# Perceiver layer on one core: the first context prepared among the last self group's masks, query items copied by ScalarE, three sums added by GpSimd

**Profiler page.** How to read it: one execution, slowest core, us unless ns; L and a number is a source line. 1 busy time by engine, 2 the same in 40 slices (tenths; PEclk the granted TensorE clock), 3 DMA queues, 4 the chain that set the end, 5 groups by cost and what they waited for, 6 DMA issues and landing times. The chain is left out here.

```text
span 1565.3 us, 26244 instructions
## 1 busy us (share of the span) xinstructions
PE 1406.5 (90%) x10361; PEld 677.9 (43%) x10361; DVE 1061.7 (68%) x2090; ACT 729.7 (47%) x871; POOL 564.0 (36%) x453
## 2 busy tenths in 40 slices
PE   4688885799999999999999999999999877889887
PEld 3355663233333333333333333333333444566656
DVE  8679997676766666666666666666665047778684
ACT  1446552354455555555555555555554331233424
POOL 5113326243654344344344344344342022323120
PEclk9999997799999999999999999999999988899999
DMA  7000000301111121121121121121120000000000
GB/s 131 1 1 1 0 22 1 98 19 46 29 52 45 30 52 45 30 52 46 29 52 45 30 52 45 30 52 45 30 52 8 22 7 7 1 7 8 8 1 14
DMA packets 75780, 48.84 MB, mean 31 GB/s; under 512 B 39432, under 2 KB 66704, under 8 KB 75664
## 3 DMA queue, kind: packets, MB, share of 16 engines
q1 hardware_dynamic: 73776, 47.23, 12.3%
q10 hardware_dynamic: 1888, 0.01, 0.1%
HBM read 30.04 MB, written 1.18 MB: 20 GB/s over the span
## 5 line engine op out<-in xcount | busy, mean ns | idle before, releaser
L1446 ACT ACTIVATE cross_expd<-banks 128x1024 f32<-128x1024 f32 x384 | 390.0, 1023 | 398.6 <-PE banks L1512 396.9
L1512 PE MATMUL banks<-ahead_q,ahead_ctx_T 64*128 64x512 f16 x3072 | 393.2, 378 | 4.1 <-DMA ahead_q<-ahead_max_rows 1.8
L1529 PE MATMUL banks<-cross_expd,keys 128*64 128x512 f32 (+1 forms) x1664 | 392.5, 602 | 4.9 <-ACT cross_expd L1446 0.3
L1116 DVE TENSOR_REDUCE ahead_part_max<-banks 128x1 f32<-128x512 f32 x256 | 174.9, 683 | 193.9 <-PE banks L1063 192.6
L1512 PEld LDWEIGHTS banks<-ahead_q,ahead_ctx_T 64*128 64x128 f16 x3072 | 147.9, 94 | 151.8 <-DMA ahead_q<-ahead_max_rows 27.4
L1529 PEld LDWEIGHTS banks<-cross_expd,keys 128*64 128x64 f32 (+1 forms) x1664 | 109.7, 136 | 190.7 <-issue 167.3
L1117 DVE TENSOR_REDUCE ahead_part_max<-banks 128x1 f32<-128x512 f32 x256 | 174.2, 680 | 0.0
L967 POOL TENSOR_TENSOR keys<-keys,context_mean 128x832 f32<-128x832 f32 x32 | 50.6, 1580 | 340.1 <-DVE context_mean L1000 294.5
L1063 PE MATMUL banks<-ahead_ctx_T,ahead_q 64*128 64x512 f16 (+1 forms) x1024 | 151.0, 331 | 9.9 <-DVE ahead_part_max L1117 5.8
L976 POOL TENSOR_TENSOR context_rstd<-context_var,minus_half 128x13 f32<-128x13 f32 x32 | 77.7, 2428 | 168.7 <-DVE context_var L1006 168.7
L1120 DVE TENSOR_REDUCE ahead_part_max<-banks 128x2 f32<-128x512 f32 x128 | 88.1, 688 | 60.6 <-PE banks L1063 58.3
(11 more groups left out here) (265 smaller groups left out, 1947.4 us busy)
## 6 DMA issues: line engine op xcount, KB each, us to landing
ahead_q<-keys SPq DMA_DIRECT2D x120, 128.0 KB, 2.4
keys<-in_ctx SPq DMA_DIRECT2D x32, 384.0 KB
keys<-inverse_rows SPq DMA_DIRECT2D x64, 128.0 KB, 2.9
prep_x<-in_x SPq DMA_DIRECT2D x4, 256.0 KB, 4.8
li_a<-in_L_xattn_a_li_w SPq DMA_DIRECT2D x4, 256.0 KB, 4.2
ahead_q<-ahead_max_rows SPq DMA_DIRECT2D x64, 2.0 KB
attended<-in_L_ffn_expert_w SPq DMA_DIRECT2D x1, 1024.0 KB, 6.8
inverse_den<-attended SPq DMA_DIRECT2D x64, 2.0 KB, 2.0
```

The source lines that it names most:

```text
L1116: reduce(part_max[:, k, 0:1], bank, AX.X, ALU.max).then_inc(done, 1)
L1446: act.activation(expd[:, e:e + 2, 512 * (j % 2):512 * (j % 2) + 512], two, ACT.Exp, scale=SCORE_SCALE / QUERY_SCALE).then_inc(exp_done, 1)
L1512: last = nc.tensor.matmul(ps[:, SCORE + 2 * k + r, :], ctx_T[rows, slot_of(i), at:at + P], q[rows, slot_of(i), 512 * half:512 * half + 512 ...
L1529: last = nc.tensor.matmul(ps[CY * half:CY * half + CY, SUM, :], ctx_n[0:m, slot_of(i), j, :], expd[0:m, k, 512 * half:512 * half + 512], s ...
```

**Old kernel.**

- median of 3 runs: 1567.75 us (1567.18 to 1575.2)
- profiled execution: 1568.17 us, its span 1565.3 us
- busy, share of the span: PE 90%, VectorE (DVE) 68%, ScalarE (ACT) 47%, GpSimd (POOL) 36%
- mean granted TensorE clock: 0.975
- 120 to 240 us: busy of 120 us: PE 102.2, DVE 111.8, ACT 60.8, POOL 38.8
- 240 to 255 us: busy of 15 us: PE 1.7, DVE 10.4, ACT 1.0, POOL 11.6

**Computes.**

```python
xn = _ln(x, lnx_g, lnx_b); yn = _ln(y, lny_g, lny_b)
q = jnp.einsum('bsc,hcd->bhsd', xn, wq)
k = jnp.einsum('btc,hcd->bhtd', yn, wk)
v = jnp.einsum('btc,hcd->bhtd', yn, wv)
a = jax.nn.softmax(jnp.einsum('bhsd,bhtd->bhst', q, k) * D ** (-0.5), axis=-1)
if causal: a = a * mask                      # after the softmax
o = jnp.einsum('bhst,bhtd->bhsd', a, v)...   # H=16, D=32
x_out = x + o @ li1_w + li1_b
h = jax.nn.gelu(_ln(x_out, ln3_g, ln3_b) @ li2_w + li2_b, approximate=False)
return x_out + h @ li3_w + li3_b
...
x = _ln(xx, ln1_g, ln1_b)
x = x + _mha(x, x, a1..., causal=True)       # self attention: latent_self_attention
x = _ln(x, ln2_g, ln2_b)
return x + _mha(x, ee, a2..., causal=False)  # cross attention to the context
```

**Patch.** Five things are moved. The query items (0 to 3) are copied out of PSUM in one piece of 128 partitions by ScalarE, where ScalarE and VectorE had copied 64 partitions each; VectorE's semaphore now counts the key and value items alone. Three sums of 128x512 (the start of the new output with a bias, and two for the residual with a bias) go from VectorE to GpSimd. In the last pass the clearing and loading of the first contexts come ahead of the masks, and the first context's means, centring, variances and reciprocal square root lie between them; the square root is now a stage of its own ("root"). In the end part the feed-forward comes earlier among the maxima, the last normalisation (apply5) stands ahead of the rest of the maxima, and a one-column exponential ("table") on ScalarE follows the last gelu.

```diff
         QUERY, KEY, VALUE, ITEMS = 0, 4, 8, 12
+        SHARED = ITEMS - KEY
         TURN, SUMS = 7, 6
...
                     att2 probs3 item3 att3 item4 turnq item5 item6 item7 item8 item9 item10 item11"""
-        ON_DVE = """resid shift0 shift1 normalise0 shift2 normalise1 shift3 take4 normalise2 normalise3 moments4 item0 item1 apply4
-                    item2 item3 moments5 apply5 start moments3 item4 item5 item6 apply3 item7 item8 item9 item10 item11"""
-        ON_POOL = "mask0 mask1 mask2 mask3 power4 keep4 power5 power3"
+        ON_DVE = """shift0 shift1 normalise0 shift2 normalise1 shift3 take4 normalise2 normalise3 moments4 apply4 moments5 apply5
+                    moments3 item4 item5 item6 apply3 item7 item8 item9 item10 item11"""
+        ON_POOL = "resid mask0 mask1 mask2 mask3 power4 start keep4 power5 power3"
         BEFORE = ("turn3", "hid", "mlp", "resid", "take4", "moments4", "apply4", "keep4", "moments5", "apply5", "turnq", "power4", "power5")
...
                          att2 probs3 query3 att3 turned0 turned1 turnq"""
-        LAST_ON_DVE = """resid shift0 shift1 normalise0 shift2 normalise1 shift3 take4 normalise2 normalise3 means0 query0 moments4 query1
-                         apply4 query2 moments5 query3 variances0 apply5 start means1 moments3 turned0 turned1 variances1 long0 apply3"""
-        LAST_ON_POOL = "mask0 mask1 clear mask2 mask3 power4 centre0 keep4 power5 scale0 split0 centre1 power3"
-        END_ON_PE = """long0 long1 long2 turn3 long3 hid0 hid1 long4 hid2 long5 hid3 long6 long7 mlp next0 next1
+        LAST_ON_DVE = """shift0 shift1 normalise0 shift2 normalise1 shift3 means0 take4 normalise2 variances0 normalise3 moments4
+                         query0 query1 apply4 query2 moments5 query3 means1 apply5 moments3 turned0 turned1 long0 apply3"""
+        LAST_ON_POOL = "resid clear mask0 mask1 centre0 mask2 root0 mask3 power4 scale0 split0 start keep4 power5 centre1 power3"
+        END_ON_PE = """long0 long1 turn3 long2 hid0 hid1 long3 hid2 long4 hid3 long5 mlp long6 long7 next0 next1
                        short0 short2 short4 short6 rest0 rest1 rows turnq"""
-        END_ON_ACT = "turn3 hid0 hid1 hid2 hid3 long0 long1 long2 long3 long4 long5 long6 long7 next0 next1 turnq"
-        END_ON_DVE = """long1 resid long2 long3 long4 long5 long6 long7 take4 moments4 next0 next1 short0 short2 apply4 short4 moments5
-                        short6 rest0 rest1 rows apply5"""
-        END_ON_POOL = "scale1 split1 power4 keep4 power5"
+        END_ON_ACT = "turn3 hid0 hid1 hid2 hid3 table long0 long1 long2 long3 long4 long5 long6 long7 next0 next1 turnq"
+        END_ON_DVE = """long1 variances1 long2 long3 long4 long5 take4 moments4 long6 long7 next0 next1 short0 apply4 short2 moments5
+                        short4 short6 apply5 rest0 rest1 rows"""
+        END_ON_POOL = "resid root1 scale1 split1 power4 keep4 power5"
         AHEAD = ("query", "turned", "long", "next", "short", "rest", "rows")
...
             if n < KEY:
-                return [[(queries[S * h:S * h + S, n, :], ps[S * h:S * h + S, bank, :])] for h in range(2)]
+                return [[(queries[:, n, :], ps[:, bank, :])], []]
             if n < VALUE:
...
                             norms.on_pool(pool, x, 0, w["minus_half"])
+                        elif stage == "start":
+                            if not (isinstance(x, int) and x == 0):
+                                pool.wait_ge(x3_ready, x)
+                            pool.tensor_tensor(xo[:, :, :], w["x3"][:, bass.ds(x * GT, GT), :], wide_row(w, "L0_xattn_a1_li1_b"), ALU.add).then_inc(started, 1)
+                        elif stage == "resid":
+                            pool.wait_ge(n3_ready, x)
+                            pool.tensor_tensor(xo[:, :, :], xo[:, :, :], w["x3"][:, bass.ds((x - 1) * GT, GT), :], ALU.add).then_inc(residual, 1)
+                            pool.wait_ge(residual, x * 2 - 1)
+                            pool.tensor_tensor(xo[:, :, :], xo[:, :, :], wide_row(w, "L0_xattn_a1_li3_b"), ALU.add).then_inc(residual, 1)
                         elif stage == "clear":
                             pool.wait_ge(scored, GROUPS * pairs)
-                            pool.wait_ge(masked, x * pairs + 2)
+                            pool.wait_ge(residual, x * 2)
                             context.clear(pool)
...
                             context.centre(pool, p, p)
+                        elif stage == "root":
+                            context.root(pool, p)
                         elif stage == "scale":
...
-                            pool.wait_ge(x3_ready, x)
+                            if isinstance(x, int) and x == GROUPS:
+                                pool.wait_ge(x3_ready, x)
                             pool.tensor_copy(w["x3"][:, bass.ds((x - 1) * GT, GT), :], x3[:, :, :]).then_inc(x3_kept, 1)
...
+                            if p < KEY:
+                                continue
                             dve.wait_ge(items_filled, (x + 1) * ITEMS + (p + 1))
...
                             last.then_inc(items_by_dve, 1)
-                        elif stage == "start":
-                            tt(xo[:, :, :], x1(), wide_row(w, "L0_xattn_a1_li1_b"), ALU.add).then_inc(started, 1)
                         elif stage == "moments3":
...
                             norms.apply(dve, x, 0, n0, xo).then_inc(n3_ready, 1)
-                        elif stage == "resid":
-                            dve.wait_ge(n3_ready, x)
-                            tt(xo[:, :, :], xo[:, :, :], w["x3"][:, bass.ds(y * GT, GT), :], ALU.add).then_inc(residual, 1)
-                            dve.wait_ge(residual, y * 2 + 1)
-                            tt(xo[:, :, :], xo[:, :, :], wide_row(w, "L0_xattn_a1_li3_b"), ALU.add).then_inc(residual, 1)
                         elif stage == "take4":
...
                             act.activation(hid[:, p, :], ps[:, HID + p % 2, :], ACT.Gelu, bias=w["li2_b"]["a1"][:, p:p + 1]).then_inc(hid_ready, 1)
+                        elif stage == "table":
+                            act.activation(xnT[:, 0:1], w["ident"][:, 0:1], ACT.Exp)
                         elif stage == "turnq":
...
                                 pe.wait_ge(items_by_act, (x + 1) * ITEMS + (p - 3))
-                                pe.wait_ge(items_by_dve, (x + 1) * ITEMS + (p - 3))
+                            if p >= KEY + 4:
+                                pe.wait_ge(items_by_dve, (x + 1) * SHARED + (p - KEY - 3))
                             if p < VALUE:
...
                                 pe.wait_ge(items_by_act, x * ITEMS + ITEMS)
-                                pe.wait_ge(items_by_dve, x * ITEMS + ITEMS)
+                                pe.wait_ge(items_by_dve, x * SHARED + SHARED)
                             else:
...
         self.centre(pool, x, slot)
+        self.root(pool, x)
         self.scale(pool, x, slot)
...
+    def root(self, pool, x):
+        pool.wait_ge(self.var_ready, x + 1)
+        pool.tensor_tensor(self.rstd[:, :], self.var[:, :], self.w["minus_half"][:, 0:TJ], ALU.pow).then_inc(self.pool_steps, 1)
     def scale(self, pool, x, slot):
...
         n = self.n[:, slot, :, :]
-        pool.wait_ge(self.var_ready, x + 1)
-        pool.tensor_tensor(self.rstd[:, :], self.var[:, :], self.w["minus_half"][:, 0:TJ], ALU.pow).then_inc(self.pool_steps, 1)
         pool.wait_ge(self.pool_steps, base + 1)
...
             dve.wait_ge(self.copied, (0 if kind == "turn" else 2) + k + 1)
+            if k == 0:
+                dve.wait_ge(self.done, n)
             dve.sem_inc(self.done, 1)
```

**Predicted.** VectorE was taken to pace the self passes, with a chain over GpSimd ending the last one. Gains of 3.7 + 2.5 + 3 + 0.5 = 9.7 us, rounded down to 9, gave 1558.8 us, range 1551.5 to 1564.5.

**After the run.** Run time stayed within half a per cent, down by 0.33%.

The changed kernel takes 1565.02 us (median of 11 runs, 1560.99 to 1570.94), the kernel before 1569.55 us (median of 11 runs beside them). The ratio is 0.9967, 95% interval 0.9955 to 0.9979: faster by 5.2 us, between 3.3 and 7.1 us. Single runs of one kernel lie up to 10 us apart, so the stages are compared in the profiled executions; the one of after has a span of 1564.2 us at a mean granted clock of 0.971.

A forecast was written before the change was run, and what follows sets the result against it.

The forecast's parts named there:

- the end part: Behind the self passes: the feed-forward wait changes place more than it goes; with the sums gone, 0.5 us gained.
- the first group's keys: Ahead of the first self pass: VectorE starts on the key copies sooner, an estimated gain of 2.5 us.
- The two passes in the loop: Repeated self passes: two query copies and the first sum leave VectorE's path, 1.85 us a pass, 3.7 us for two.
- two of the four query copies were all but hidden: Repeated self passes: the first two copies lie under GpSimd's reciprocal square root, so moving them gives nothing.
- The last pass: Last self pass: waits of 13.09 and 5.31 us go, most is given back; first maxima start 3 us earlier.
- stalls of VectorE beside wide GpSimd work: Last self pass: VectorE's operations between SBUF tiles stand still during GpSimd's wide work; four small ones took 3.69 us.
- what follows would only start earlier: Cross attention and the tail, 1,270 us: not touched by the change, so they should only start earlier.

**Why the prediction missed.**

The prediction was 1558.8 us, 9 us below the kernel before (1567.75 us in the three runs known then, 1569.55 us in eleven) and with a range of 1551.5 to 1564.5; measured were 1565.02 us and a gain of 5.2 us (3.3 to 7.1). The direction was right, and the size was not. Two terms of the sum failed: the end part, forecast as a gain of 0.5 us, lost 3.8 us, and the first group's keys, forecast to give 2.5 us, gave 0.1 us with the first pass taken in. The main cause of the measured gain is the load taken off VectorE in the self passes (the copies of the query projections given to ScalarE, three sums given to GpSimd): with only that part of the change the kernel took 0.9973 of the time before (0.9962 to 0.9984), 4.2 us less.

- The two passes in the loop were to give 3.7 us. They gave 3.9 us (48.06 to 46.10 us each). The reading was right that two of the four query copies were all but hidden under GpSimd's square root of 1.01 us, so that only some 2 of the 4.7 us taken off VectorE per pass (four copies, 1.30 us for each two, and three sums of 0.69 us) lay on the path. Two of the sums stood ahead of the next pass's first row maximum, where VectorE waits for score products in any case: 0.68 us before, 2.05 us after. Where the copies stood, VectorE now waits 1.14 and 1.48 us for GpSimd.
- VectorE was to start sooner on the first group's keys, for 2.5 us. This step failed. Before the change VectorE already waited for TensorE ahead of each of the four query copies. Timeline of the kernel before:

```profile
49.13 0.69 DVE L670 COPY self_queries<-banks 64x512 f32<-64x512 f32 x1 [9.09 <-PE banks L791]
50.84 0.69 DVE L670 COPY self_queries<-banks 64x512 f32<-64x512 f32 x1 [1.01 <-PE banks L791]
52.54 0.69 DVE L670 COPY self_queries<-banks 64x512 f32<-64x512 f32 x1 [1.01 <-PE banks L791]
```

  A copy of 0.69 us behind a product that comes every 1.7 us sets no pace; the load was summed, and the idle time beside it not read. The stretch up to the first row maximum did get 0.97 us shorter, since TensorE's products sped up from one every 1.7 us to one every 0.86 us one item earlier, and the first pass got 0.90 us longer. Neither is all the change's doing. A kernel that kept the old code in both and differed only later also had the faster products one item earlier and took 18.90 us for that stretch, against 19.49 us before and 18.52 us after, so at most 0.4 us are left for the change. The same kernel took 48.45 us for the first pass, against 47.20 us before, at a granted clock of 0.56 in place of 0.66 in the ten microseconds from 74 us. That the clock is the reason is read from the windows and was not tested.
- The last pass, where the first context's preparation was moved ahead among the masks, was to give 3 us, with most of the 13.09 us of TensorE's wait given back to stalls of VectorE beside wide GpSimd work. It gave 2.7 us, and the mechanism was shown: TensorE's wait fell to 1.79 us, and one of 7.03 us for VectorE's last normalisation (apply5) took its place. With GpSimd's centring of the second context put behind apply5, apply5 took 1.11 us and not 3.76, and the first maximum of the context's scores came 2.7 us sooner. The Trainium skill, "SBUF — State Buffer", section "Who interferes with whom", says that GpSimd shares one pair of SBUF ports with VectorE, which VectorE needs for an operation with two SBUF inputs or in a two-port mode, while a reduction never contends. By that rule, the trace agrees: the row maxima kept their 1.22 us beside the masks, while tensor_scalar operations stood still.
- The end part was to give 0.5 us, since VectorE's wait of 1.87 us for the feed-forward's products was to change place more than go. It took 3.8 us more (31.82 to 35.62 us), and this is the term that fails worst. With the feed-forward put back to its old place in the end part it took 32.75 us, and cross attention began 2.4 us sooner than in the changed kernel. The feed-forward's place in the lists did not set when it ran: its chain hangs on the normalisation ahead of it, the transposition and the gelu, and its output products began 11.7 us behind the first maximum with either order. What the new place did change is that the hidden layer's matmuls (3.78 us for the first two stages) came ahead of the fourth pair of score products and the output products (3.84 us) ahead of the last two pairs. VectorE, which could have reduced maxima in that time, waited 2.28 and 3.07 us, and only 1.19 and 1.87 us with the old order: 2.3 us more, about the four maxima that now come behind the feed-forward. In the kernel before, the residual sums and the maxima had filled all but 1.87 us, and the sums taken off VectorE there were worth nothing: in a kernel with the old order and the sums on GpSimd a new wait of 2.8 us stood in their place.
- The other 0.9 us of the end part's 3.8 stay with the old order too (32.75 us). Most of it goes with a lower granted clock: the first two matmul stages of the hidden layer took 3.21 us in the kernel before and 3.78 us after. The granted clock was 0.69 over the first 4 us of the hidden layer in the kernel before and 0.50 to 0.53 in the four kernels with the sums on GpSimd, and the feed-forward's products reached VectorE 15.03 us behind the first maximum before, and 15.6 to 15.9 us in the three of those four whose normalisation did not stall. A kernel that kept the sums on VectorE had 0.67 and 15.09 us. Why the clock was lower there was not tested.
- Of the terms, 3.9 + 0.1 + 2.7 - 3.8 make 2.9 us at the start of cross attention. The prediction held that what follows would only start earlier. In the profiled executions cross attention, with its code unchanged, was 1.7 us shorter. Part of the reason can be read in windows by engine, the kernel before and then the changed one:

```profile
288.00:290.00 2.00, 1.01 (x6) 0.52 (x8) 0.00 (x0) 1.42 (x2) 0.00 (x0) 0.50 0.11 34
290.00:292.00 2.00, 2.00 (x13) 0.78 (x10) 0.66 (x2) 1.24 (x2) 0.00 (x0) 0.50 0.73 249
292.00:294.00 2.00, 2.00 (x16) 1.16 (x14) 0.63 (x2) 0.95 (x1) 0.00 (x0) 0.50 0.95 273
294.00:296.00 2.00, 2.00 (x20) 0.92 (x16) 0.36 (x1) 0.75 (x3) 0.00 (x0) 0.81 1.05 287
```
```profile
286.00:288.00 2.00, 1.38 (x8) 0.55 (x10) 0.00 (x0) 0.00 (x0) 0.00 (x0) 0.50 0.39 99
288.00:290.00 2.00, 2.00 (x14) 0.62 (x10) 1.02 (x2) 1.02 (x1) 0.00 (x0) 0.54 0.70 211
290.00:292.00 2.00, 2.00 (x28) 1.23 (x26) 0.27 (x1) 1.61 (x2) 0.00 (x0) 1.00 1.02 316
```

  TensorE's granted clock is at its lower level of 1.2 GHz behind the thinly used end part. Cross attention began at 288.99 us before and at 286.62 us after. The slice from 294 us at 0.81 and the slice from 288 us at 0.54 put the return of the full clock (1.00, 2.4 GHz) at about 294.8 and 289.9 us. So some 5.8 us of its matmuls ran at half clock before, and 3.2 us after. An estimate from these two: 2.6 us less at half the clock are worth 1.3 us of matmuls. All six kernels of this study keep to the pattern: the two with 5.7 and 5.8 us of it took 946.4 and 944.2 us for cross attention, the four with 2.9 to 4.1 us of it took 941.6 to 942.9 us. That the clock alone makes this difference is argued from the windows and was not tested, and the 2.2 us between the first two are not explained by it. The Trainium skill, "TensorE: Matmul & The Clock Gate", section "What's actually happening", has the throttled clock as the default, released by activity. By that rule, the trace agrees: TensorE was busy for 1.17 of the 5 us from 280 us in the kernel before, at 0.50, and the clock came back after it had been busy throughout from 290 us.
- What stays open is the part of the program behind cross attention. Its length varies by 4 us between the six profiled executions, and the timed ratios of the changed kernel and of the one with the old end order (0.9967 and 0.9961) have intervals that overlap, so the cost of the new end order is known from the timelines only.

**What to carry to other kernels.**

Moving a stage ahead in an engine's list helps only if its inputs are there; otherwise it just blocks what stood behind it and could have run, so read what the moved stage waits for, and what would have filled that wait. Before an engine's load is counted as pace, read the idle time ahead of each operation: 0.69 us of copying behind a product every 1.7 us is free. Wide GpSimd work put beside VectorE's operations between SBUF tiles must be charged with their stall (four operations took 3.76 us in place of 1.11), while work beside reductions from PSUM is nearly free (the row maxima kept 1.22 us).

**What the runs showed of the hardware.**

A GpSimd operation on a small tile, though slow, did not stall VectorE as the wide ones did. In the kernel that had only the first context's preparation moved, a reciprocal square root of 2.43 us over 128x13 lay beside the normalisation of the fourth softmax tile, and the product with two SBUF inputs kept its 1.22 us, where beside the centring's square of 1.57 us the same operation took 2.34 us. Timeline:

```profile
226.82 1.57 POOL L972 TENSOR_TENSOR keys<-keys 128x832 f32<-128x832 f32 x1
227.13 2.34 DVE L667 TENSOR_TENSOR self_prob<-self_prob,self_rden 128x1024 f32<-128x1024 f32 x1
...
232.02 2.43 POOL L977 TENSOR_TENSOR context_rstd<-context_var,minus_half 128x13 f32<-128x13 f32 x1
233.38 1.22 DVE L667 TENSOR_TENSOR self_prob<-self_prob,self_rden 128x1024 f32<-128x1024 f32 x1
```

Also not expected: ScalarE's copy of 512 columns from PSUM took 0.59 us for 128 partitions and 0.58 us for 64 (medians of 16 each), so giving it the whole tile freed 0.69 us of VectorE at almost no price.
